# A two-stage sequence kernel on eight cores: engine orders, one-element steps, the bias split and the row layout of x and y reworked

## The chip, the cores and the metric

One Trainium2 chip, 8 cores. Each core runs the same program on one sequence of the batch and they exchange nothing. The metric is the device time of the slowest core, in microseconds (us). A measurement of this kernel can tell about 1% from no change.

## The reference, cut to what matters

```python
# x: (8, 2048, 1024) f32; one batch entry to a core
z = layernorm(x)
xn = z * rsqrt(mean(z*z) + EPS_RMS)
M = (xn @ W_m.T).reshape(B, T, 256, 2, 2)
M = M / max(norm of each 2x2, 1e-6)
S = M[t] @ M[t-1] @ ... @ M[0]           # prefix product along T
h = (S @ v).reshape(B, T, 512)
x = x + (z + out_scale * (h @ W_proj.T))
n = layernorm(x)
x = x + tanh(n @ W1 @ W2 @ W3 + bias)
```

## The kernel before

The 2048 rows of a core are worked in four pieces q of 512 rows, each of four tiles jt of 128 rows; n = 4q + jt numbers the tiles. Every engine has its own list of steps, written out by hand, and runs it strictly in that order; semaphores join them.

- **First layer, in.** Tiles of x are loaded (piece 0 by SP, four loads of 512 KB, L237; piece 1 by POOL in two halves of 1 MB, L391; pieces 2 and 3 by POOL whole, L396), all f32. The POOL queue also carries the weights, in this order: the four parts of the scan weights (L373), w1 (L376), w2 (L380), w3 (L385), each cast to bf16 on the way. Row statistics are taken by DVE for pieces 0 and 1 (`stats_in`, L1003 to L1015) and by ACT for pieces 2 and 3 (`stats_act`, L730 to L734: a copy and a square over the tile, each with a sum, and two one-element steps). The inverse roots come from POOL for piece 0 (`rstd0`, L408 and L409, two one-element powers) and from ACT for the others (`rstd`, L703, L704). `apply1` (ACT L720, DVE L1040) writes the normalized bf16 tile, PE transposes it (`turn`, L486) and ACT copies it out of PSUM (`turned_out`, L740). Piece 3 and all of the second layer are transposed by DMA instead (L279, L290).
- **Scan input.** `scan_in` (m(q, h, ep), L503; for m(0,0,0) `scan_first`, L518, in two halves) is 16 matmuls of 128x512. ACT evicts each result twice (`m_out`, L752 and L756, the square). `norm_add`, `norm_sum` (DVE L1047, L1053), `inverse` (ACT L762, L763) and `norm_mul` (DVE L1060) divide by the norm.
- **Scan.** DVE runs a tree up (`up_mul`, `up_add`) and down (`down_mul`, `down_add`), then the leaves (`leaf_mul` L1167, `leaf_add` L1172 and L1178, which counts `scan_done`); ACT's `cast` (L772) writes the other half of hT.
- **Folded weights.** fold1 (L534) and fold2 (L548), 8 blocks of 16 matmuls each, form W1 W2 W3 once; ACT evicts them (L778, L783). fold1(0) needs all of w1 and the first part of w2; fold1(2), (4), (6) the next parts. W_proj is scaled by ACT (`scale_wp`, L835) and turned by DMA on SP (`turn_wp`, L273); SP's `load_second(0)`, the second load of x (L247), stands behind these.
- **Second layer.** p(q, jt) is `proj` (L563, 8 matmuls); `residual` (DVE L1205) adds it to x with a row sum; `moments` (ACT L789 one element, L794 square with sum), `rstd2` (POOL L414, L417) and `apply2` (ACT L801, L803) normalize; f(q, jt) is `bias` (L579) and `ffn` (L590, 16 matmuls); `tanh` (L826), `last_add` (DVE L1220), `store` (SP L303).

PSUM is four pairs of banks, given out round-robin by `pe_order` (L35): the job n of that list takes pair n mod 4 and PE waits until the job four places earlier has been read. `warm` (L472) is matmuls on ones, there to occupy PE.

The bias is brought in as a row by three ACT-issued loads to partitions 0, 64 and 96 (L841), split into three bf16 parts by DVE on tiles of 1024 columns (`split_bias`, L1186 to L1198) and gathered by twelve small loads (L257).

In DRAM a row of x or y is 4 KB. Partition p of tile jt holds row 256*(jt//2) + 2p + jt%2 of its piece:

```python
    x_v = x_d.rearrange("(q jj p par) d -> q p jj (par d)", q=4, jj=2, p=128, par=2)
    def rows(d_v, q, jt):
        return d_v[q, :, jt // 2, D * (jt % 2):D * (jt % 2 + 1)]
```

## Time and profile before

| | us |
|---|---|
| time, median of 3 runs | 243.34 |
| the three runs | 243.37, 243.34, 241.56 |
| span of the profiled execution, slowest core (6) | 241.0 |
| the profiled execution's other cores | 237.6 to 240.7 |
| what lies around the span, if that execution is like the median | 2.3 |

The span runs from the first to the last instruction on a core. The profiled execution's whole time is not listed apart from its spans, so it is taken as its span and 2.3 us. PE is TensorE, DVE VectorE, ACT ScalarE, POOL GpSimd, SP SyncE; a queue name with q is the engine's DMA-issuing side. "x16" is a count of instructions.

### The profile page before, as it was taken

How to read it: one execution, taken by the hardware profiler on the slowest of the kernel's cores; microseconds unless marked ns; L12 is line 12 of the kernel's file. 1: busy time of each engine (PE TensorE's matmuls, PEld its weight loads, DVE VectorE, ACT ScalarE, POOL GpSimd, SP SyncE). 2: the span in 40 equal slices, each digit the busy share in tenths (PEclk: the TensorE clock that was granted, in tenths of full speed). 3: DMA queues.
4: the chain of work that ended last, by engine and by line, in shares of the span. 5: the costliest groups of instructions: out<-in, count | busy, mean ns of one | idle time of the engine just before them, and what ended most of it. 6: DMA issues, size and time to landing. Idle time of an engine off the chain costs nothing.

```text
span 241.0 us, 3894 instructions; the slowest of 8 cores (237.6 to 241.0 us)
## 1 busy us (share of the span) xinstructions
PE 216.7 (90%) x1151; PEld 105.3 (44%) x1170; DVE 197.3 (82%) x322; ACT 175.2 (73%) x263; POOL 42.6 (18%) x68
## 2 busy tenths in 40 slices
PE   6658399599999999999999999999988999999992
PEld 6657154244444544444444444434433444444440
DVE  0387868999769999889999999999999889786533
ACT  2065468798899999999996637956999883598631
POOL 2387002000000000000000002106641420053100
PEclk9959989889999999999999999999999999999999
DMA  5899999999994189206446999220406199939984
GB/s 70 280 182 275 173 252 261 176 173 232 274 169 81 36 156 318 53 3 124 93 90 165 315 296 353 49 48 8 81 16 117 16 343 303 304 124 238 303 289 175
DMA packets 33419, 42.27 MB, mean 175 GB/s; under 512 B 26995, under 2 KB 26995, under 8 KB 31222
## 3 DMA queue, kind: packets, MB, share of 16 engines
q1 hardware_dynamic: 29984, 25.19, 36.9%
q0 software_dynamic: 3120, 16.78, 32.1%
q8 instruction: 10, 0.16, 0.3%
q10 hardware_dynamic: 294, 0.05, 0.1%
q14 instruction: 11, 0.09, 0.1%
HBM read 35.70 MB, written 8.39 MB: 183 GB/s over the span
## 4 chain that ended last, share of the span: by engine, by line
PE 29%; ACT 24%; issue 18%; DMA 14%; DVE 10%; POOL 3%; ACTq 1%; DVEq 0%; POOLq 0%; SPq 0%
PE ps L590 13%; PE ps L503 9%; DMA ws<-w_scan 6%; DMA xnT<-w 4%; PE ps L563 4%; DMA xs<-x 3%; ACT sq L756 3%; ACT xn L732 3%; PE ps L548 3%; ACT xn L730 3%; ACT w L778 3%; DVE tmp L1085 2%; ACT xnT L740 2%; POOL r L417 1%; DVE ab L1083 1%
## 5 line engine op out<-in xcount | busy, mean ns | idle before, releaser
L503 PE MATMUL ps<-xnT,ws 128*128 128x512 bf16 x235 | 55.6, 397 | 7.2 <-DMA ws<-w_scan 3.8
L590 PE MATMUL ps<-w,xnT 128*128 128x512 bf16 x250 | 56.1, 380 | 1.3 <-issue 0.8
L503 PEld LDWEIGHTS ps<-xnT,ws 128*128 128x128 bf16 x240 | 24.0, 101 | 37.5 <-issue 12.3
L590 PEld LDWEIGHTS ps<-w,xnT 128*128 128x128 bf16 x256 | 24.3, 98 | 31.2 <-issue 3.1
L563 PE MATMUL ps<-wpb,hT 128*128 128x512 bf16 x125 | 28.6, 379 | 1.9 <-ACT bt L826 1.7
L534 PE MATMUL ps<-w,w 128*128 128x512 bf16 x125 | 27.8, 379 | 1.0 <-ACT w L778 0.8
L548 PE MATMUL ps<-w,w 128*128 128x512 bf16 x126 | 28.0, 379 | 0.3
L414 POOL TENSOR_SCALAR ve<-ss 128x1 f32<-128x1 f32 x16 | 8.3, 518 | 104.0 <-ACT xn L794 71.6
L752 ACT ACTIVATE ab<-ps 128x1024 f32<-128x1024 f32 x16 | 16.4, 1024 | 8.8 <-PE ps L503 8.7
L826 ACT ACTIVATE bt<-ps 128x1024 f32<-128x1024 f32 x15 | 15.1, 1014 | 7.3 <-PE ps L590 5.8
L563 PEld LDWEIGHTS ps<-wpb,hT 128*128 128x128 bf16 x128 | 12.4, 98 | 17.1 <-issue 2.4
L534 PEld LDWEIGHTS ps<-w,w 128*128 128x128 bf16 x128 | 12.4, 98 | 15.9 <-issue 1.3
L548 PEld LDWEIGHTS ps<-w,w 128*128 128x128 bf16 x128 | 12.4, 97 | 15.5 <-issue 0.6
L1060 DVE SCALAR_TENSOR_TENSOR ab<-sq,ab 128x2048 f32<-128x2048 f32 x8 | 18.3, 2287 | 0.8 <-ACT sq L763 0.8
L1085 DVE TENSOR_TENSOR tmp<-ab 128x1024 f32<-128x1024 f32 (+7 forms) x30 | 17.3, 577 | 0.0
L417 POOL TENSOR_TENSOR r<-ve,mhalf 128x1 f32<-128x1 f32 x16 | 16.4, 1025 | 2.7 <-POOL ve L414 0.5
L756 ACT ACTIVATE sq<-ps 128x1024 f32<-128x1024 f32 x16 | 16.4, 1026 | 0.0
L1127 DVE TENSOR_TENSOR ab<-ab,tmp 128x1024 f32<-128x1024 f32 (+6 forms) x28 | 12.9, 460 | 2.2
L1147 DVE TENSOR_TENSOR tmp<-ab,S 128x8 f32<-128x8 f32 (+6 forms) x28 | 11.8, 422 | 2.3
L1003 DVE BATCH_NORM_STATS2 bn<-xs 128x6 f32<-128x512 f32 x8 | 5.5, 684 | 10.0 <-DMA xs<-x 10.0
L720 ACT ACTIVATE xn<-xs,bxn,lnr 128x1024 bf16<-128x1024 f32 x11 | 13.1, 1238 | 0.2
L1155 DVE TENSOR_TENSOR S<-tmp 128x4 f32<-128x4 f32 (+7 forms) x32 | 10.8, 339 | 2.5 <-DVE tmp L1147 0.5
(97 smaller groups left out, 325.8 us busy)
## 6 DMA issues: line engine op xcount, KB each, us to landing
xs<-x POOLq DMA_DIRECT2D x2, 2048.0 KB, 23.8
w<-w_ffn POOLq DMA_DIRECT2D x8, 512.0 KB, 18.3
xs<-x SPq DMA_DIRECT2D x2, 2048.0 KB, 13.7
y<-xs SPq DMA_DIRECT2D x8, 512.0 KB, 3.6
xs<-x SPq DMA_DIRECT2D x4, 512.0 KB, 9.5
ws<-w_scan POOLq DMA_DIRECT2D x4, 512.0 KB, 15.6
xs<-x POOLq DMA_DIRECT2D x2, 1024.0 KB, 11.9
w<-w_ffn1t POOLq DMA_DIRECT2D x2, 1024.0 KB, 28.1
```

Of the source, the lines that this page charges most:

```text
L417: e.tensor_tensor(r2[:, n:n + 1], ve[:, n:n + 1], mhalf[:, :], OP.pow).then_inc(r2_ready, 1)
L503: mm = e.matmul(pair("m", q, h, ep)[:, 512 * e2:512 * (e2 + 1)], ws[:, job, e2, g, :], xnT[:, q % 2, g, :], start=(g == 0), stop=(g == 7))
L534: mm = e.matmul(pair("f1", eb)[:, 512 * c:512 * (c + 1)], w2[:, eb, k, :], w1[:, k, 512 * c:512 * (c + 1)], start=(k == 0), stop=(k == 7))
L548: mm = e.matmul(pair("f2", cb)[:, 512 * f:512 * (f + 1)], w12[:, k, 128 * cb:128 * (cb + 1)], w3[:, k, 512 * f:512 * (f + 1)], start=(k == ...
L563: mm = e.matmul(pair("p", q, jt)[:, 512 * c:512 * (c + 1)], hT[:, q % 2, kt, jt % 2, 128 * (jt // 2):128 * (jt // 2 + 1)], wpb[:, kt, 512 ...
L590: mm = e.matmul(pair("f", q, jt)[:, 512 * c:512 * (c + 1)], xnT[:, q % 2, g, 128 * jt:128 * (jt + 1)], w123[:, g, 512 * c:512 * (c + 1)], ...
L720: e.activation(xn1[:, jt, :], xs[:, SLOT1[q], jt, :], AF.Identity, bias=bxn[:, n:n + 1], scale=lnr[:, 1, n:n + 1]).then_inc(xn01_ready[q][ ...
L752: e.activation(ab[:, q % 2, 2 * ep:2 * ep + 2, :, h, :], src[:, :].rearrange("p (e a u) -> p e a u", e=2, a=2), AF.Copy)
L756: e.activation(sq[:, h, 2 * ep:2 * ep + 2, :], src[:, :].rearrange("p (e t) -> p e t", e=2), AF.Square).then_inc(sem_free("m", q, h, ep), 1)
L826: e.activation(bt[:, n % NBT, :], pair("f", q, jt)[:, :], AF.Tanh).then_inc(sem_free("f", q, jt), 1)
L1060: e.scalar_tensor_tensor(m, inv.unsqueeze(1).broadcast_to([128, 4, 2, 256]), 1e6, m, OP.min, OP.mult).then_inc(normed[h], 1)
L1085: return step(e.tensor_tensor(t, late[:, :, 1, :].unsqueeze(2).broadcast_to(shape), early[:, 1, :, :].unsqueeze(1).broadcast_to(shape), OP ...
```

## The change

It reorders the steps on all five engines, replaces one-element steps, splits the bias on 32 partitions of 32 columns, and lays x and y out anew in DRAM (done on the host, outside the time). The arithmetic result is the same. In words:

- DRAM rows: each tile of piece 0, and each tile of y, is a contiguous block of 512 KB; in pieces 1 to 3 of x the rows of one partition follow one another (16 KB).
- `rstd0` is one power over two elements; `stats_act` loses its two one-element steps, `moments` its one; `rstd2` gains one (the negated mean) on POOL.
- `apply1` on DVE subtracts the mean and no longer waits for the shift; ACT computes the shift for tiles 0 and 1 only.
- The twenty `warm` matmuls between the first transposes stand ahead of them; `ones` is set earlier on POOL.
- Loads on the POOL queue: x piece 1, first half; scan weights 1; x piece 1, second half; scan weights 2, 3. `load_last` (the second load of piece 3) moves from behind rstd2(9) to behind rstd2(3).
- On PE `bias(0,0)` moves ahead of proj(1,3), `bias(2,1)` ahead of proj(3,3), and the order of jobs in PSUM changes with them.

```diff
@@ -75,12 +75,12 @@
...
     sc_d = nc.dram_tensor("scale_c", [128, 8], F32, kind="ExternalInput").ap()
-    bb_d = nc.dram_tensor("bias_row", [1, 1024], F32, kind="ExternalInput").ap()
+    bb_d = nc.dram_tensor("bias_row", [32, 32], F32, kind="ExternalInput").ap()
     vi_d = nc.dram_tensor("v_init", [128, 2, 2], F32, kind="ExternalInput").ap()
...
-    y_v = y_d.rearrange("(q jj p par) d -> q p jj (par d)", q=4, jj=2, p=128, par=2)
+    tiles = [d.rearrange("(q jt p) d -> q jt p d", q=4, jt=4) for d in (x_d, y_d)]
+    x_v = x_d.rearrange("(q p jj par) d -> q p jj (par d)", q=4, jj=2, p=128, par=2)
 
     with contextlib.ExitStack() as stack:
@@ -122,11 +122,9 @@
...
-        hT_base = (nc._sbuf_addr_for_side("left") + 31) // 32 * 32
         hT = tile("hT", [128, 2, 4, 2, 256], BF16)
-        brow = nc.alloc_sbuf_tensor_at("brow", [128, 2, D], F32, offset=hT_base).ap()
-
-        bias3 = tile("bias3", [128, D], BF16)
+        brow = tile("brow", [32, 2, 32])
+        bias3 = tile("bias3", [32, 3, 32], BF16)
@@ -207,9 +206,9 @@
...
-
-            return d_v[q, :, jt // 2, D * (jt % 2):D * (jt % 2 + 1)]
+        def rows(tiled, q, jt):
+
+            return tiled[q, jt]
 
...
             def load_first(q, jt):
                 e.dma_start(out=xs[:, SLOT1[q], jt, :],
-                            in_=rows(x_v, q, jt)).then_inc(x_in[q][jt], 16)
+                            in_=rows(tiles[0], q, jt)).then_inc(x_in[q][jt], 16)
 
...
+                if q == 0:
+                    e.dma_start(out=xs[:, SLOT2[q]],
+                                in_=tiles[0][q].rearrange("jt p d -> p jt d")).then_inc(x2_in[q], 16)
+                    return
                 e.dma_start(out=piece(xs[:, SLOT2[q]] if q < 2 else xthird),
...
 
                 e.wait_ge(bias_split, 1)
-                e.wait_ge(g_step, 5)
-                for part, row in enumerate((0, 64, 96)):
+                e.wait_ge(g_step, 4)
+                for part in range(3):
                     for g in range(4):
                         c = g % 2
                         e.dma_start(out=bias2[32 * g + part:32 * g + part + 1, :],
-                                    in_=bias3[row:row + 1, 512 * c:512 * (c + 1)]).then_inc(
+                                    in_=bias3[16 * c:16 * (c + 1), part, :]).then_inc(
@@ -332,12 +335,12 @@
             turn(1, 1)
             turn(1, 2)
             turn(1, 3)
+            store(0, 0)
             turn(2, 0)
             turn(2, 1)
-            turn(2, 2)
-            store(0, 0)
             store(0, 1)
             store(0, 2)
+            turn(2, 2)
             store(0, 3)
@@ -363,7 +366,6 @@
         def pool_program(e):
             e.memset(mhalf[:, :], -0.5).then_inc(g_step, 1)
             e.memset(one[:, :], 1.0).then_inc(g_step, 1)
-            e.memset(brow[:, 0, :], 0.0).then_inc(g_step, 1)
             e.memset(ones[:, :], 1.0).then_inc(g_step, 1)
             e.memset(bias2[:, :], 0.0).then_inc(g_step, 1)
...
+                                OP.pow).then_inc(root0_ready, 1)
 
             def rstd2(n):
+                wait_read(e, "p", n // 4, n % 4)
+                e.tensor_scalar(nm[:, n:n + 1], xsum[:, n:n + 1], -1.0 / D, None,
+                                OP.mult).then_inc(v2_ready, 1)
                 e.wait_ge(sq2_ready, n + 1)
-                e.tensor_scalar(ve[:, n:n + 1], ss[:, n:n + 1], 1.0 / D, EPS_LN,
+                e.tensor_scalar(ve[:, n:n + 1], ss[:, n:n + 1], 1.0 / D ** 3, EPS_LN,
                                 OP.mult, OP.add).then_inc(v2_ready, 1)
-                e.wait_ge(v2_ready, n + 1)
-                e.tensor_tensor(r2[:, n:n + 1], ve[:, n:n + 1], mhalf[:, :],
+                e.wait_ge(v2_ready, 2 * (n + 1))
+                e.tensor_tensor(r2[:, n:n + 1], ve[:, n:n + 1], mhalf[:, 0:1],
                                 OP.pow).then_inc(r2_ready, 1)
 
 
             load_ws(0)
+            rstd0(0)
             load_first(1, 0)
-            load_first(1, 1)
-            rstd0(0)
             load_ws(1)
-            load_ws(2)
             rstd0(1)
             rstd0(2)
+            load_first(1, 1)
+            load_ws(2)
@@ -444,13 +448,13 @@
             rstd2(1)
             rstd2(2)
             rstd2(3)
+            load_last()
             rstd2(4)
             rstd2(5)
             rstd2(6)
             rstd2(7)
@@ -596,10 +600,10 @@
                 mm.then_inc(sem_full("f", q, jt), 1)
 
             warm(110)
+            warm(10)
+            warm(10)
             turn(0, 0)
-            warm(10)
             turn(0, 1)
-            warm(10)
             turn(0, 2)
...
             proj(0, 1)
             proj(0, 2)
+            fold2(5)
             proj(0, 3)
-            fold2(5)
             proj(1, 0)
             proj(1, 1)
+            fold2(6)
             proj(1, 2)
-            fold2(6)
             fold2(7)
+            bias(0, 0)
             proj(1, 3)
-            bias(0, 0)
             ffn(0, 0)
             ffn(0, 1)
             bias(0, 1)
+            proj(2, 0)
             ffn(0, 2)
@@ -706,13 +710,16 @@
...
             def shift0(jt):
 
-                e.wait_ge(lnr_ready, jt + 1)
+                e.wait_ge(root0_ready, jt + 1)
                 e.activation(bxn[:, jt:jt + 1], negm[:, jt:jt + 1], AF.Copy,
-                             scale=lnr[:, 1, jt:jt + 1]).then_inc(ln_ready, 1)
+                             scale=lnr[:, 1, jt:jt + 1]).then_inc(shift0_ready, 1)
 
             def apply1(q, jt):
                 n = 4 * q + jt
-                e.wait_ge(ln_ready, n + 1)
+                if q == 0:
+                    e.wait_ge(shift0_ready, n + 1)
+                else:
+                    e.wait_ge(ln_ready, n - 5)
                 if q > 3:
                     e.wait_ge(turned1[jt], 16 * (q - 3))
                 elif q >= 1:
@@ -727,11 +734,11 @@
...
                 src = xs[:, SLOT1[q], jt, :]
-                step(e.activation(xn[:, 2, :], src, AF.Copy, accum_out=sx[:, n:n + 1]))
-                step(e.activation(mv[:, n, 0:1], sx[:, n:n + 1], AF.Copy, scale=1.0 / D))
-                step(e.activation(xn[:, 2, :], src, AF.Square, bias=mv[:, n, 0:1], scale=-1.0,
-                                  accum_out=ssx[:, n:n + 1]))
-                e.activation(mv[:, n, 1:2], ssx[:, n:n + 1], AF.Copy, scale=1.0 / D).then_inc(mv_ready, 1)
+                step(e.activation(xn[:, 1, :], src, AF.Copy, accum_out=sx[:, n:n + 1]))
+                if n > 8:
+                    e.wait_ge(mv_ready, n - 8)
+                e.activation(xn[:, 2, :], src, AF.Square, bias=sx[:, n:n + 1], scale=-1.0 * D,
+                             accum_out=ssx[:, n:n + 1]).then_inc(mv_ready, 1)
@@ -786,13 +793,12 @@
...
                 n = 4 * q + jt
                 wait_read(e, "p", q, jt)
-                step(e.activation(nm[:, n:n + 1], xsum[:, n:n + 1], AF.Copy, scale=-1.0 / D))
                 if n == 8:
                     wait_full(e, "f2", 7)
                 elif 3 <= n < 8:
                     e.wait_ge(*turned2(n - 3))
                 e.activation(xn2(n), xslot(q, jt), AF.Square,
-                             bias=nm[:, n:n + 1],
...
-            e.wait_ge(g_step, 3)
-            for row in (0, 64, 96):
-                e.dma_start(out=brow[row:row + 1, 0, :], in_=bb_d).then_inc(bias_in, 16)
+            e.dma_start(out=brow[:, 0, :], in_=bb_d).then_inc(bias_in, 16)
             e.dma_start(out=vin[:, :, :], in_=vi_d).then_inc(vin_in, 16)
...
+            e.wait_ge(g_step, 2)
             e.activation(sx[:, 0:1], one[:, :], AF.Ln)
...
             turned_out(0, 1)
             turned_out(0, 2)
             turned_out(0, 3)
             rstd(1, 0, 2)
+            m_out(0, 0, 0)
+            m_out(0, 0, 1)
             rstd(1, 2, 4)
-            m_out(0, 0, 0)
-            apply1(1, 2)
-            m_out(0, 0, 1)
             turned_out(1, 0)
             turned_out(1, 1)
+            apply1(1, 2)
             inverse(0, 0)
+            m_out(0, 1, 0)
             turned_out(1, 2)
-            m_out(0, 1, 0)
+            turned_out(1, 3)
             m_out(0, 1, 1)
-            turned_out(1, 3)
+            stats_act(2, 0)
             inverse(0, 1)
-            stats_act(2, 0)
             stats_act(2, 1)
             m_out(1, 0, 0)
             m_out(1, 0, 1)
             m_out(1, 1, 0)
-            m_out(1, 1, 1)
             stats_act(2, 2)
             stats_act(2, 3)
+            rstd(2, 0, 4)
+            m_out(1, 1, 1)
@@ -904,79 +907,79 @@
             m_out(2, 1, 1)
             apply1(3, 0)
             apply1(3, 1)
+            inverse(2, 0)
+            inverse(2, 1)
             apply1(3, 2)
             apply1(3, 3)
+            fold2_out(0)
+            fold2_out(1)
             scale_wp(0)
-            inverse(2, 0)
-            fold2_out(0)
             scale_wp(1)
+            fold2_out(2)
             scale_wp(2)
             scale_wp(3)
-            inverse(2, 1)
             scale_wp(4)
-            fold2_out(1)
-            fold2_out(2)
+            scale_wp(5)
             fold2_out(3)
+            m_out(3, 0, 0)
+            scale_wp(6)
@@ -1009,36 +1012,48 @@
                 else:
                     e.wait_ge(mv_ready, 4 * (q - 2) + hi)
                 sl = slice(4 * q + lo, 4 * q + hi)
+                if q == 0 and lo < 2:
+                    e.tensor_scalar(negm[:, sl], mv[:, sl, 0], -1.0, None, OP.mult)
+                var, unit = (mv[:, sl, 1], 1.0) if q < 2 else (ssx[:, sl], 1.0 / D ** 3)
+                e.tensor_scalar(lnin[:, 0, sl], var, unit, EPS_LN, OP.mult, OP.add)
+                e.tensor_scalar(lnin[:, 1, sl], var, unit * (1.0 + EPS_RMS),
+                                EPS_LN * EPS_RMS, OP.mult, OP.add).then_inc(var_ready, 1)
+
+            def rooted(q, jt):
...
-                e.tensor_scalar(lnin[:, 0, sl], mv[:, sl, 1], EPS_LN, None, OP.add)
-                e.tensor_scalar(lnin[:, 1, sl], mv[:, sl, 1], 1.0 + EPS_RMS,
-                                EPS_LN * EPS_RMS, OP.mult, OP.add).then_inc(var_ready, 1)
-
-            batches = [4]
+                    return root0_ready, jt + 1
+                return lnr_ready, 1 + jt // 2 if q == 1 else 1 + q
...
+                step(e.scalar_tensor_tensor(br[:, sl], m, unit, lnr[:, 0, sl],
...
             def apply1(q, jt):
                 n = 4 * q + jt
-                e.wait_ge(ln_ready, n + 1)
+                e.wait_ge(*rooted(q, jt))
                 if q >= 1:
                     e.wait_ge(turned, n - 3)
-                e.tensor_scalar(xn1[:, jt, :], xs[:, SLOT1[q], jt, :], lnr[:, 1, n:n + 1],
-                                bxn[:, n:n + 1], OP.mult, OP.add).then_inc(xn01_ready[q][jt], 1)
+                e.tensor_scalar(xn1[:, jt, :], xs[:, SLOT1[q], jt, :], mv[:, n, 0:1],
+                                lnr[:, 1, n:n + 1], OP.subtract, OP.mult).then_inc(
+                                    xn01_ready[q][jt], 1)
...
-                    e.wait_ge(bias_in, 48)
-                    done["bias", i] = step(e.tensor_copy(bias3[:, :], bias))
+                    e.wait_ge(bias_in, 16)
+                    done["bias", i] = step(e.tensor_copy(bias3[:, 0, :], bias))
...
                 e.wait_ge(v_step, done["bias", i - 1])
                 if i == 1:
-                    done["bias", i] = step(e.tensor_tensor(rest[64:, :], bias[64:, :], bias3[64:, :],
-                                                           OP.subtract))
+                    done["bias", i] = step(e.tensor_tensor(rest, bias, bias3[:, 0, :], OP.subtract))
                 elif i == 2:
-                    done["bias", i] = step(e.tensor_copy(bias3[64:, :], rest[64:, :]))
+                    done["bias", i] = step(e.tensor_copy(bias3[:, 1, :], rest))
@@ -1224,23 +1237,21 @@
             stats_in(0, 1, 2)
             stats_in(0, 2, 3)
             stats_in(0, 3, 4)
+            apply1(0, 2)
+            residual_factors(0)
             split_bias(0)
-            apply1(0, 2)
             apply1(0, 3)
-            residual_factors(0)
             stats_in(1, 0, 2)
-            stats_in(1, 2, 4)
-            stats_out(1, 0, 2)
-            stats_out(1, 2, 4)
             apply1(1, 0)
             split_bias(1)
+            split_bias(2)
             apply1(1, 1)
-            split_bias(2)
+            stats_in(1, 2, 4)
+            stats_out(1, 2, 4)
+            apply1(1, 3)
+            norm_add(0, 0)
             split_bias(3)
-            norm_add(0, 0)
             norm_sum(0, 0)
-            apply1(1, 3)
-            split_bias(4)
             norm_mul(0, 0)
...
+            norm_sum(1, 0)
             up_mul(0, 4)
-            norm_add(1, 1)
             up_add(0, 4)
+            stats_in(2, 0, 4)
...
             up_add(0, 6)
-            norm_sum(1, 1)
             up_mul(0, 7)
             up_add(0, 7)
             up_mul(0, 8)
+            norm_add(1, 1)
             up_add(0, 8)
             start(0)
...
             up_add(2, 6)
             up_mul(2, 7)
-            norm_sum(3, 0)
             up_add(2, 7)
+            norm_add(3, 1)
+            residual(0, 0)
             up_mul(2, 8)
...
-            residual(1, 1)
             down_mul(2, 3)
             down_add(2, 3)
             down_mul(2, 2)
             down_add(2, 2)
+            residual(1, 2)
             down_mul(2, 1)
             down_add(2, 1)
-            residual(1, 2)
@@ -1427,19 +1439,19 @@
             down_add(3, 2)
             down_mul(3, 1)
             down_add(3, 1)
+            last_add(0, 3)
             leaf_mul(3)
             leaf_add(3)
-            last_add(0, 3)
@@ -1510,6 +1522,19 @@
             "w_ffn1t": np.ascontiguousarray(w1t), "w_ffn2": np.ascontiguousarray(w2),
             "w_ffn3": np.ascontiguousarray(w3), "scale_c": sb, "bias_row": bb,
             "v_init": vi, "ident": idm}
+
+
+def rows_in(x):
+
+    t = x.reshape(4, 2, 128, 2, D)
+    first = t[0].transpose(0, 2, 1, 3).reshape(512, D)
+    rest = t[1:].transpose(0, 2, 1, 3, 4).reshape(1536, D)
+    return np.ascontiguousarray(np.concatenate([first, rest]))
+
+
+def rows_out(y):
+
+    return y.reshape(4, 2, 2, 128, D).transpose(0, 1, 3, 2, 4).reshape(T, D)
 
 
 def kernel(L0_attn_x, L0_attn_W_m, L0_attn_v_vec, L0_attn_W_proj,
```

## Rows read from the trace of the kernel before

**Rows 1.** The page, part 1: busy us (share of the span) xinstructions.

```profile
PE 216.7 (90%) x1151; PEld 105.3 (44%) x1170; DVE 197.3 (82%) x322; ACT 175.2 (73%) x263; POOL 42.6 (18%) x68
```

**Rows 2.** Timeline of PE, core 6: start us, us busy, what, [idle before <-releaser].

```profile
21.02 3.66 PE L518 MATMUL ps<-xnT,ws 128*128 128x256 bf16 x32
28.50 5.08 PE L503 MATMUL ps<-xnT,ws 128*128 128x512 bf16 x15 [3.82 <-DMA ws<-w_scan]
...
45.12 15.66 PE L503 MATMUL ps<-xnT,ws 128*128 128x512 bf16 x63 [2.84 <-ACT xnT L740]
60.62 17.43 PE L534 MATMUL ps<-w,w 128*128 128x512 bf16 x78
...
207.52 7.07 PE L563 MATMUL ps<-wpb,hT 128*128 128x512 bf16 x32
...
226.30 10.31 PE L590 MATMUL ps<-w,xnT 128*128 128x512 bf16 x47 [0.16 <-issue]
```

**Rows 3.** Timeline of PE, core 7, same columns.

```profile
20.35 6.08 PE L518 MATMUL ps<-xnT,ws 128*128 128x256 bf16 x32
```

**Rows 4.** Core 7, 21 to 24 us: length, PE busy (x), granted clock (1.00 is 2.4 GHz).

```profile
core 7: us, PE busy (x), PEclk, DMA share, GB/s
21.00:24.00 3.00, 3.00 (x16) 0.50 1.03 158
```

**Rows 5.** Lines that issue loads on the POOL queue, core 6: issue, time to landing.

```profile
L373 POOL DMA_DIRECT2D ws<-w_scan x3: 548/577/577, 12.8 to 19.1; - x3
...
DMA to landing us min/median/max: 15.4/15.8/17.7
...
L391 POOL DMA_DIRECT2D xs<-x x2: 542/546/551, 10.7 to 11.2; - x2
...
DMA to landing us min/median/max: 10.4/11.9/13.4
...
L380 POOL DMA_DIRECT2D w<-w_ffn x1: 558/558/558, 22.8 to 22.8; - x1
...
DMA to landing us min/median/max: 33.2/33.2/33.2
```

**Rows 6.** The line of the second x loads, the first of them, core 6.

```profile
L247 SPq DMA_DIRECT2D xs<-x x1: 532/532/532, 127.9 to 127.9; - x1
...
DMA to landing us min/median/max: 10.9/10.9/10.9
```

**Rows 7.** Timeline, first 20 us: first a row of core 2, then three of core 6.

```profile
7.94 0.69 DVE L1003 BATCH_NORM_STATS2 bn<-xs 128x6 f32<-128x512 f32 x1 [7.94 <-DMA xs<-x]
...
9.43 0.69 DVE L1003 BATCH_NORM_STATS2 bn<-xs 128x6 f32<-128x512 f32 x1 [9.43 <-DMA xs<-x]
...
11.73 0.59 POOL L408 TENSOR_TENSOR lnr<-lnin,mhalf 128x1 f32<-128x1 f32 x1
...
19.62 0.81 DVE L1040 TENSOR_SCALAR xn<-xs,lnr,bxn 128x1024 bf16<-128x1024 f32 x1 [0.90 <-ACT bxn L710]
```

**Rows 8.** Timeline of DVE, core 6, chosen steps of the scan and the residual.

```profile
47.83 2.29 DVE L1060 SCALAR_TENSOR_TENSOR ab<-sq,ab 128x2048 f32<-128x2048 f32 x1 [0.41 <-ACT sq L763]
...
62.92 1.23 DVE L1047 TENSOR_TENSOR sq<-sq 128x1024 f32<-128x1024 f32 x1 [1.19 <-ACT sq L756]
...
141.11 1.28 DVE L1205 SCALAR_TENSOR_TENSOR xs<-xs,s,ps 128x1024 f32<-128x1024 f32 x1
...
159.33 1.27 DVE L1205 SCALAR_TENSOR_TENSOR xs<-xs,s,ps 128x1024 f32<-128x1024 f32 x1
...
203.37 1.23 DVE L1178 TENSOR_TENSOR hT<-tmp 128x1024 bf16<-128x1024 f32 x1
```

**Rows 9.** Groups by line: xcount | busy us, mean ns | idle before, releaser.

```profile
L740 ACT ACTIVATE xnT<-ps 128x1024 bf16<-128x1024 bf16 x12 | 11.7, 1025 | 0.2 <-issue 0.2
...
L1220 DVE SCALAR_TENSOR_TENSOR xs<-xs,br,bt 128x1024 f32<-128x1024 f32 x8 | 10.0, 1280 | 0.0
...
L789 ACT ACTIVATE nm<-xsum 128x1 f32<-128x1 f32 x16 | 3.1, 193 | 6.0 <-DVE xs L1205 3.7 <-DVE xlast L1205 1.8 <-DVE xthird L1205 0.6
```

193 lines of the change are left out of this document (92 added, 101 removed), and 20 rows, old and new, of the table order.

## The prediction

> **What bounds the kernel now.** I read the page first: PE is busy 90% of the span [rows 1], so a gain can only come from the tenth in which it isn't, from matmuls at the lower clock, or from what lies ahead of and behind its stream. Then the timeline of PE on core 6, the slowest. The reader is to see in it that work runs in long unbroken blocks from 60.62 us on, and that the losses stand ahead of that [rows 2]: 3.82 us of waiting for the second part of the scan weights, 2.84 us of waiting for `turned_out`, and after each of the two waits matmuls that take double time. The size of that: the four m(1) jobs are 64 matmuls from 45.12 to 60.62, 15.5 us; at the pace of fold1 (80 matmuls in 17.43 us, 0.216 each, two records missing) they would take 13.8, so 1.7 us is lost. m(0,0,1), 16 matmuls from 28.50, would take 3.5 and its busy row says 5.08: 1.4 us. The last ffn ends at 226.30 + 10.31 = 236.6; the 4.4 us behind it (last tanh, last add, last store) the change leaves alone.
>
> Then the loads, since the first of these waits is one. On the POOL queue they land in the order of issue. From [rows 5]: x(1) first half 10.7 + 10.4 = 21.1, second half 11.2 + 13.4 = 24.6, scan weights 1 at 12.8 + 15.4 = 28.2, part 2 at 13.3 + 17.7 = 31.0, part 3 at 19.1 + 15.8 = 34.9, first part of w2 at 22.8 + 33.2 = 56.0. Last the timeline of DVE: its scan is a second chain nearly as long as PE's. Scan 3 ends at 203.37 + 1.23 = 204.6 [rows 8] and p(3,0), which needs it and `cast(3)`, starts at 207.52 [rows 2]: PE can be pulled in by about 2.8 us there for nothing, further only if DVE comes along.
>
> **The head.** POOL's two powers for tile 0 become one: 0.59 us less [rows 7], less again by 0.3 as the x loads no longer stand ahead. The tile's transposes start 0.8 us earlier. What starts the scan input is tile 3, whose `apply1` on DVE runs at 19.62 [rows 7]; it no longer waits behind ACT's shift, a second power and the 1024-column bias copy, and I put it at 18.2, 1.4 earlier: the statistics of tile 3 end at 17.0 on either kernel, since the four tiles are already there and DVE needs 1.88 for each; then come apply1(0,2), 0.81, and the residual factors, which wait for POOL's last root at 17.9. Its transposes then end at 19.9 and `scan_first` starts there, not at 21.02.
>
> The twenty warm matmuls move ahead of the first transposes. PE then has nothing from about 10.3 to 13.8 and little until 19.9. Core 7 shows the price: there the granted clock is 0.50 in 21 to 24 us [rows 4], the level of 1.2 GHz, and `scan_first` takes 6.08 us [rows 3] where core 6 takes 3.66 [rows 2]. I take 6.0, so it ends at 25.9. The bounds are 3.7 (clock kept) and 6.1. This costs nothing by itself as long as the weights land no earlier than that, which is what the next edit brings.
>
> The Trainium skill says of this, in TensorE: Matmul & The Clock Gate, Part 1, that the throttled state is the default and that activity releases it; it speaks against taking the warm matmuls out from between the transposes. By that rule the estimate is the 6.0 taken here; if the clock were held it would be 3.7, and as the weights wait ends last either way the sum would move by 1.2 us at most, for that matmul block alone. That the trace agrees is seen on core 7, at 6.08.
>
> Scan weights 1 now stand ahead of x(1), second half. One 1 MB half takes 24.6 - 21.1 = 3.5 us, so the weights land at 28.2 - 3.5 = 24.7 and that half at 28.2. m(0,0,1) starts at 25.9, right behind `scan_first`, at the higher clock, and ends at 29.4 instead of about 33.4. Parts 2 and 3 land as before: m(0,1,0) waits for 31.0 to 31.3, m(0,1,1) ends at 34.9 + 3.5 = 38.4. Transposes of tiles 6 and 7 and two `turned_out` of 1.03 us [rows 9] put m(1,0,0) at 40.9, against 45.12: 4.2 us. The other road to the same point is x(1), second half, at 28.2, then statistics, ACT's rstd, which now holds up the ACT queue and with it turned_out(1,0) and (1,1), apply1(1,2), inverse(0,0) and an eviction: it too comes out at 40 to 41. The wait of PE shrinks to 1.5 us, and as I expect the clock to stay up, m(1) takes 13.8: it ends at 54.7, 5.9 us earlier than 60.62. But fold1(0) needs w2 at 56.0. So the lead is **4.6 us**, set by the loads.
>
> **Moves counted at nothing.** `ones` is set 0.9 us earlier, so the 130 warm matmuls end at about 10.3, ahead of the first tile's transposes at 13.8. The three bias loads on ACT's queue become one and no longer wait for the memset; nobody is waiting there before 9 us. The twelve loads that gather the bias move to after 60 us, on a queue of SP with nothing behind them that is due before 84, and bias(0,0) wants them at 155. `load_last` goes out at about 164 instead of 189; rstd2(4) to (9) now stand behind it and its wait for scan 2, but tile (1,0) is wanted by PE only at 180. It takes the load of 2 MB out of the stretch in which the DMA transposes of piece 2 run, worth at most the 0.3 that PE waits for one of them; I count nothing. store(0,0) to (0,2) stand earlier in SP's list, ahead of turn(2,0) to (2,2), whose readers come at 192 and later; last_add(0,2) is done at about 191, so this is the one of them that could hold a transpose up, by less than 1 us.
>
> **Small steps and the bias.** Each `moments` loses a one-element ACT step of 0.19 us [rows 9] plus its wait, each `stats_act` two such: 8 x 0.5 + 16 x 0.3 = 9 us less in ACT's queue. ACT isn't what PE waits for after 60 us, so I count it at nothing in the sum; its cover is used up if ACT falls behind, for which this is the margin. POOL gets 16 steps, each done while ACT squares the tile (1.15 us): nothing, and at the price of a contended power 0.6 each if that cover were gone. The bias copies on DVE drop from 1024 columns to 32, some 3.7 us less, all ahead of 40 us where DVE waits for others anyway: nothing in the sum.
>
> **DVE's lead.** norm_mul(0,1), at 47.83 now [rows 8], comes behind inverse(0,1), which ACT reaches only after evicting m(0,1,1) (two passes of 1.0 behind turned_out(1,3) at 40.8: 42.7), one `stats_act` (2.5) and its own two passes (1.4): 46.7, a lead of only 1.1. norm_add(1,1) moves behind up_mul(0,8), so its wait of 1.19 [rows 8] goes, and another of 0.5: lead 2.8 to 2.9. From there to scan 3 DVE is busy nearly throughout. The new order puts last_add(0,3), 1.28 us [rows 9], ahead of leaf_mul(3). Scan 3 so ends at 204.6 - 2.9 + 1.2 = 202.9, and p(3,0) starts at 202.7 to 203 (`cast` needs only the first half of leaf_add): 4.6 earlier than 207.52.
>
> **Between.** PE is ahead of DVE now, and every place where it takes a PSUM pair that a DVE step must empty can stall. I went through them. f2(4) needs fold2_out(0), which stands behind inverse(2,0) and so behind norm_sum(2,0), moved back to after down_add(1,2): about 1.4 us at 114. bias(0,0) now stands ahead of p(1,3) and takes the pair of p(1,2), read by residual(1,2). That residual starts at 159.33 [rows 8]; ahead of down_mul(2,1) and with DVE's lead it ends at 160.6 - 2.0 - 2.9 + 0.2 = 155.9, against PE at 154.9: 1 us. bias(1,0) waits for residual(2,1): 1 us; bias(1,1) 0.7. These eat PE's lead down to DVE's and are not added to it. At p(3,0) both are 4.6 ahead.
>
> **The end.** last_add(1,0), (1,1), (1,2) and residual(3,0), (3,1) stand in a row behind leaf_add(3): 202.8 + 3 x 1.22 + 2 x 1.22 = 208.9, and bias(2,1), now ahead of p(3,3), waits for the last of them: PE would be there at 207.9, so 1.0 us is given back, less the 0.6 of small gaps that the present tail has. Net **4.2 us**: last ffn at 232.4, span 236.8.
>
> **Layout.** The packets stay rows of 4 KB for the tiles of piece 0 and the stores, so I count it at nothing. The first tile is read at 9.43 on core 6 and at 7.94 on core 2 [rows 7]; were it the layout that holds core 6 back, all loads would move up by up to 1.5 us. On the other side the second load of piece 0 goes over to 4 KB rows (the rival below). I take nothing, and keep +1.5 and -1.5.
>
> **Sum.** 241.0 - 4.2 = 236.8, with 2.3 around the span **239.1 us**, against the median of 243.34.
>
> **The rivals.** *DVE gets no lead* (0.13): the norm of m(0,1) still waits for ACT and the two waits come back elsewhere. PE then meets DVE at every pair; p(3,0) can start at 204.6 + 1.2 + 0.2 = 206, 1.5 earlier, of which the wait at bias(2,1) takes 0.5: 242.3. For it: DVE is busy 82% and hardly ever idle after 85 us; against: its waits at 47 and 62.9 are in plain sight. *The layout helps* (0.15): the first tile at 7.94 on every core, the loads with it; f2, the folds and DVE move up by 1.5: 237.6. *The second x load is late* (0.08), the one on the other side: `load_second(0)` lands 10.9 us after its issue [rows 6]. In the new order scale_wp(7) stands behind m_out(3,0,0), so the issue is at 126.6 and the landing at 137.5, while residual(0,0), now ahead of up_mul(2,8), is reached at 139.2 (141.11 in [rows 8], less the lead, plus norm_add(3,1)). If 4 KB rows halve its pace or it shares the queue evenly with the load behind it, it lands at 145 to 148 and holds the whole of scan 2 and 3: from 143.4 on the gain is gone, and at 147 the time is 239.1 + 7.8 - 1 = 246. *The clock stays down longer* (0.14): PE's waits of 1.5 at 40, 1.4 at 114 and 1 at 155 each bring on the lower level as the one of 2.84 does now, 1.7 us each. Of the first all but 0.4 is hidden behind w2 at 56.0, of the second 1.0 behind the wait at bias(0,0), of the third 1.0 behind that at bias(1,0): 0.4 + 0.7 + 0.7 = 1.8, so 240.9. For it: two waits of the present trace are followed by double times; against: both were of 2.8 us and more.
>
> **Numbers.** Forecast as worked out 0.50, layout 0.15, clock 0.14, no lead 0.13, late load 0.08. A measurement of this kernel can tell about 1%, 2.4 us, so faster is below 240.9: all of the layout case, 0.9 of the forecast, half of the clock case, little of the rest: 0.66. Slower, above 245.8: 0.06. Within 1%: 0.28. The range of 8 in 10 runs from 236.4 to 242.9.
>
> **What would show it.** In the new profile: scan weights 1 land near 24.7 and PE's wait for them is under 1 us; `scan_first` takes 6 us at the 0.50 clock; m(1,0,0) starts near 41 and no matmul of m(1) is at double time; fold1(0) at 56, on a load; bias(0,0) and bias(2,1) wait for DVE by about 1 us; p(3,0) near 203; the tail behind the last ffn still 4.4. The forecast is wrong if the wait ahead of m(1,0,0) is still near 3 us, if residual(0,0) waits for its load, or if PE reaches p(3,0) after 205.

## The result and the profile after

The changed kernel takes **238.94 us** (median of 4 runs, 238.58 to 239.4) against 243.36 (4 runs, 241.56 to 243.39) of the kernel before on the same chip: ratio 0.9841, 95% interval 0.9811 to 0.9871. The forecast was 239.1, range 236.4 to 242.9. The profiled execution took 239.4, its cores' spans run from 234.1 (core 3) to 237.8 us (core 1); before they ran from 237.6 to 241.0. Executions in which one die ran slow at a lower granted clock, or that end over 1.5% above the fastest of their kernel, are left out of every median, mean over executions and ratio below.

The timeline of PE on core 1, now the slowest, answers to [rows 2] (start us, us busy, what, idle before and its releaser):

```profile
18.03 1.01 PE L490 MATMUL ps<-ident_sb,xn 128*128 128x128 bf16 x8 [0.74 <-DVE xn L1054]
18.84 5.18 PE L522 MATMUL ps<-xnT,ws 128*128 128x256 bf16 x32
23.86 3.62 PE L507 MATMUL ps<-xnT,ws 128*128 128x512 bf16 x16
...
29.71 7.07 PE L507 MATMUL ps<-xnT,ws 128*128 128x512 bf16 x32 [1.35 <-DMA ws<-w_scan]
...
39.41 13.97 PE L507 MATMUL ps<-xnT,ws 128*128 128x512 bf16 x64 [1.73 <-ACT xnT L747]
...
113.71 3.61 PE L552 MATMUL ps<-w,w 128*128 128x512 bf16 x16 [1.85 <-ACT w L790]
...
156.25 0.40 PE L583 MATMUL ps<-bias,ones 32*128 32x512 bf16 x4 [1.45 <-DVE xs L1218]
165.77 0.40 PE L583 MATMUL ps<-bias,ones 32*128 32x512 bf16 x4 [0.39 <-DVE xs L1218]
180.87 0.40 PE L583 MATMUL ps<-bias,ones 32*128 32x512 bf16 x4 [0.79 <-DVE xthird L1218]
185.21 3.61 PE L594 MATMUL ps<-w,xnT 128*128 128x512 bf16 x16 [0.38 <-DMA xnT<-xn]
203.96 5.34 PE L567 MATMUL ps<-wpb,hT 128*128 128x512 bf16 x24 [0.44 <-ACT hT L780]
209.70 0.40 PE L583 MATMUL ps<-bias,ones 32*128 32x512 bf16 x4 [0.40 <-DVE xlast L1218]
```

Of the two large waits of the head, the one for the second part of the scan weights has moved and shrunk: m(0,0,1) follows `scan_first` without one, and 1.35 us stand ahead of m(0,1,0). The one ahead of m(1,0,0) is down from 2.84 to 1.73 us, and m(1) has no double times. New are 1.85 us at f2(4) for ACT's eviction (L790), and small waits for DVE's residuals (L1218) from 156 us on. Core 6, on which the forecast was worked out, has its marks earlier still:

```profile
17.81 5.45 PE L522 MATMUL ps<-xnT,ws 128*128 128x256 bf16 x32
...
37.81 13.97 PE L507 MATMUL ps<-xnT,ws 128*128 128x512 bf16 x64 [1.73 <-ACT xnT L747]
54.39 4.13 PE L538 MATMUL ps<-w,w 128*128 128x512 bf16 x12 [2.60 <-DMA w<-w_ffn]
```

The timeline of DVE on core 0 and then core 1, first tile, answers to the first two rows of [rows 7], which stood at 7.94 and 9.43:

```profile
4.65 0.69 DVE L1006 BATCH_NORM_STATS2 bn<-xs 128x6 f32<-128x512 f32 x1 [4.65 <-DMA xs<-x]
```

```profile
6.47 0.69 DVE L1006 BATCH_NORM_STATS2 bn<-xs 128x6 f32<-128x512 f32 x1 [6.47 <-DMA xs<-x]
...
138.82 1.28 DVE L1218 SCALAR_TENSOR_TENSOR xs<-xs,s,ps 128x1024 f32<-128x1024 f32 x1 [1.24 <-DMA xs<-x]
```

The last of these is residual(0,0), which before waited for nothing; its load, the row that answers to [rows 6] (line, issue, then time to landing), core 1:

```profile
L247 SPq DMA_DIRECT2D xs<-x x1: 522/522/522, 126.3 to 126.3; - x1
DMA to landing us min/median/max: 12.4/12.4/12.4
```

Last the windows of DVE's scans 2 and 3 on core 1, from one leaf_add to the next: length, then PE, PEld, DVE, ACT and POOL busy, clock, DMA share, GB/s. Before, then after:

```profile
120.08:163.81 43.73, 43.13 (x203) 19.20 (x202) 41.54 (x65) 28.43 (x44) 6.58 (x9) 1.00 0.60 175
163.81:202.10 38.29, 36.54 (x178) 15.77 (x177) 35.56 (x60) 31.75 (x50) 13.28 (x17) 1.00 0.62 151
```

```profile
118.14:164.32 46.18, 43.84 (x205) 19.40 (x203) 42.15 (x67) 32.11 (x45) 6.65 (x12) 1.00 0.73 180
164.32:203.56 39.24, 37.64 (x181) 16.00 (x179) 36.53 (x59) 26.04 (x39) 18.89 (x25) 1.00 0.57 146
```

Core 1 reaches scan 2 1.9 us early and leaves scan 3 1.5 us late: 2.45 are lost in scan 2, 0.95 in scan 3. To see this for all cores, here are marks taken from each core's timeline and averaged over the eight (the tail is the span less the end of the last matmul). This table carries most of what follows. Each row is one execution; before and after ran on one chip, the others on the chip of their set (below), so the row of before is compared with them only across chips.

| mean of 8 cores, us | first tile read | m(1,0,0) | scan 0 ends | scan 2 ends | scan 3 ends | p(3,0) | last matmul ends | tail | span |
|---|---|---|---|---|---|---|---|---|---|
| before | 8.66 | 43.56 | 83.78 | 164.74 | 203.01 | 205.82 | 234.91 | 4.52 | 239.43 |
| after | 5.63 | 38.64 | 80.27 | 162.88 | 202.13 | 202.53 | 232.08 | 4.11 | 236.19 |
| after_again | 5.96 | 38.44 | 80.08 | 162.55 | 201.79 | 202.19 | 231.73 | 4.14 | 235.88 |
| layout_undone | 8.02 | 39.30 | 80.95 | 163.02 | 202.28 | 202.68 | 232.23 | 5.73 | 237.96 |
| layout_alone | 6.16 | 41.49 | 81.38 | 162.27 | 200.57 | 203.29 | 232.38 | 4.00 | 236.38 |
| weights_late | 5.94 | 39.64 | 81.27 | 163.68 | 202.92 | 203.32 | 232.87 | 4.15 | 237.01 |
| x_undone | 8.61 | 40.05 | 81.70 | 163.90 | 203.14 | 203.54 | 233.09 | 4.10 | 237.19 |
| y_undone | 6.03 | 39.03 | 80.69 | 163.32 | 202.57 | 202.96 | 232.51 | 6.06 | 238.57 |
| both_late | 6.25 | 39.16 | 80.81 | 163.30 | 201.55 | 202.36 | 232.24 | 4.23 | 236.47 |
| late_spread | 6.02 | 39.08 | 80.72 | 162.81 | 201.07 | 201.85 | 231.72 | 4.17 | 235.89 |
| tail_back | 5.96 | 38.42 | 80.07 | 161.82 | 200.07 | 200.88 | 230.72 | 4.24 | 234.96 |
| tile_loads | 5.82 | 38.35 | 79.99 | 160.93 | 199.17 | 199.98 | 229.82 | 4.09 | 233.91 |
| small_back | 5.91 | 39.08 | 81.31 | 163.43 | 202.70 | 203.09 | 232.65 | 4.12 | 236.76 |
| warm_between | 5.85 | 38.44 | 80.09 | 162.82 | 202.06 | 202.46 | 232.01 | 4.23 | 236.24 |

### The profile page after: what moved, and what is told of

Same layout as the page of the kernel before. It is cut to its first block, busy times and chain, and to the rows that moved or that the text cites. A ratio compares the mean times of both kernels' runs of the same rounds, so it can differ in the third digit from the quotient of the medians.

```text
span 237.8 us, 3877 instructions; the slowest of 8 cores (234.1 to 237.8 us)
## 1 busy us (share of the span) xinstructions
PE 215.8 (91%) x1170; PEld 104.8 (44%) x1170; DVE 193.5 (81%) x319; ACT 168.5 (71%) x229; POOL 44.2 (19%) x79
## 4 chain that ended last, share of the span: by engine, by line
DVE 36%; issue 24%; DMA 15%; PE 13%; ACT 6%; SPq 3%; DVEq 1%; POOL 1%; ACTq 0%; POOLq 0%
DMA xs<-x 9%; PE ps L594 9%; DMA ws<-w_scan 6%; DVE tmp L1162 6%; DVE tmp L1100 5%; DVE ab L1098 4%; DVE S L1170 3%; PE ps L507 3%; DVE ab L1142 3%; DVE tmp L1182 3%; SPq L276 3%; DVE P L1098 2%; DVE xs L1218 2%; ACT wstage L841 1%; DVE xs L1233 1%
## 5 line engine op out<-in xcount | busy, mean ns | idle before, releaser
L594 PE MATMUL ps<-w,xnT 128*128 128x512 bf16 x256 | 56.8, 379 | 0.4 <-DMA xnT<-xn 0.4
L507 PE MATMUL ps<-xnT,ws 128*128 128x512 bf16 x240 | 52.6, 379 | 3.1 <-ACT xnT L747 1.7
L507 PEld LDWEIGHTS ps<-xnT,ws 128*128 128x128 bf16 x240 | 23.4, 98 | 31.0 <-issue 3.4
L552 PE MATMUL ps<-w,w 128*128 128x512 bf16 x128 | 28.4, 379 | 2.3 <-ACT w L790 2.3
L538 PE MATMUL ps<-w,w 128*128 128x512 bf16 x128 | 28.3, 379 | 1.3 <-DMA w<-w_ffn 1.3
L552 PEld LDWEIGHTS ps<-w,w 128*128 128x128 bf16 x128 | 12.4, 98 | 17.8 <-issue 3.2
L415 POOL TENSOR_SCALAR nm<-xsum 128x1 f32<-128x1 f32 x16 | 7.4, 463 | 67.5 <-DVE xs L1218 55.0
L418 POOL TENSOR_SCALAR ve<-ss 128x1 f32<-128x1 f32 x16 | 11.7, 734 | 23.3 <-ACT w L800 12.4
L747 ACT ACTIVATE xnT<-ps 128x1024 bf16<-128x1024 bf16 x12 | 12.1, 1021 | 5.5 <-PE ps L490 5.5
L800 ACT ACTIVATE xn<-xs,xsum 128x1024 bf16<-128x1024 f32 x8 | 9.1, 1139 | 8.0 <-DVE xs L1218 7.0
```

The lines of the kernel that those rows point to most:

```text
L507: mm = e.matmul(pair("m", q, h, ep)[:, 512 * e2:512 * (e2 + 1)], ws[:, job, e2, g, :], xnT[:, q % 2, g, :], start=(g == 0), stop=(g == 7))
L538: mm = e.matmul(pair("f1", eb)[:, 512 * c:512 * (c + 1)], w2[:, eb, k, :], w1[:, k, 512 * c:512 * (c + 1)], start=(k == 0), stop=(k == 7))
L552: mm = e.matmul(pair("f2", cb)[:, 512 * f:512 * (f + 1)], w12[:, k, 128 * cb:128 * (cb + 1)], w3[:, k, 512 * f:512 * (f + 1)], start=(k == ...
L594: mm = e.matmul(pair("f", q, jt)[:, 512 * c:512 * (c + 1)], xnT[:, q % 2, g, 128 * jt:128 * (jt + 1)], w123[:, g, 512 * c:512 * (c + 1)], ...
```

## The experiments

Three sets of four kernels, each set on a chip of its own with the kernel before timed between them: before was 242.26 us (241.47 to 243.96) in the first set, 243.29 (from 241.62) in the second, 241.78 (from 241.28) in the third. Ratios are to that.

### First set: the layout against the orders

**after_again** is the changed kernel unedited. **layout_undone** is the changed kernel with x and y in the old order of rows:

```diff
-    x_v = x_d.rearrange("(q p jj par) d -> q p jj (par d)", q=4, jj=2, p=128, par=2)
+    x_v = x_d.rearrange("(q jj p par) d -> q p jj (par d)", q=4, jj=2, p=128, par=2)
...
-            return tiled[q, jt]
+            return tiled[q, :, jt // 2, D * (jt % 2):D * (jt % 2 + 1)]
```

**layout_alone** is the kernel before with the opposite edit and nothing else. **weights_late** is the changed kernel with the second x(1) load ahead of scan weights 1; two of POOL's power steps, rstd0(1) and (2), move behind the loads with it:

```diff
             load_first(1, 0)
-            load_ws(1)
-            rstd0(1)
-            rstd0(2)
             load_first(1, 1)
+            load_ws(1)
             load_ws(2)
+            rstd0(1)
+            rstd0(2)
```

> The changed kernel as it is, beside the three others on the same chip. 238.9 us, 0.984 of before. It is the mark for the three others of this call: their differences are read against it.

> The changed kernel with the rows of x and y in DRAM as before (and the second load of piece 0 in 8 KB rows again). Theory A, the prediction's main case: the layout does nothing, 238.9 us, and the first tile is still read near 6.5 us. Theory B, from the new trace (the first tile is read at 6.5 us where it was 8 to 9.4, the 4 KB packets ahead of it take 160 to 280 ns where they took 250 to 530): the layout brings the first tile 2 to 3 us forward and 1.5 to 2 us of it reach the end: 240.5 to 241 us, first tile read after 8 us.

> The kernel before with the layout of x and y alone. Theory A: 243.4 us. Theory B: the loads start faster, tiles, scan weights and DVE's scan come 1.5 to 2.5 us sooner, and PE can be pulled in by up to 2.8 us at p(3,0): 241 to 242 us.

> The changed kernel with scan weights 1 again behind the second half of x(1) on the POOL queue. If the order of these loads is what the head gains by (prediction): PE waits some 3 us for the weights behind scan_first, the lower clock follows, m(1,0,0) starts 1 to 3 us later: 240 to 241 us. If only DVE's chain counts and w2 gates fold1(0) in any case: within 0.4 us of after_again.

Measured: after_again 239.34 us, ratio 0.988 (0.9841 to 0.992); layout_undone 241.75, 0.9974 (0.9953 to 0.9996); layout_alone 240.09, 0.99 (0.9864 to 0.9935); weights_late 239.96, 0.9909 (0.9877 to 0.9942). The gain of the whole change is 2.9 us here where the first measurement had 4.4; the intervals overlap.

The layout that the prediction counted at nothing is worth 241.75 - 239.34 = 2.4 us on top of the orders, and 2.2 us (242.26 - 240.09) by itself. All the orders, steps and bias edits together bring 0.5 us without it (0.1 to 1.1 by the interval of the ratio) and 0.75 on top of it (240.09 - 239.34, with overlapping intervals). The mean of the eight spans, over all executions of the set, says the same: before 238.40, layout_undone 237.82, layout_alone 236.39, after_again 235.89, so the layout is worth 1.9 to 2.0 and the orders 0.5 to 0.6.

Where the orders' gain goes is seen in the pair of one chip that differs by them alone, layout_alone and after_again in the table. They bring m(1,0,0) forward by 3.05 us and the end of scan 0 by 1.30; scan 2 then ends 0.28 and scan 3 1.22 later than without them, and p(3,0), which had slack behind scan 3, starts 1.10 and the last matmul ends 0.65 earlier. In layout_undone another part is lost behind the last matmul: its tail is 5.73 us where before has 4.52. weights_late waits 1.1 to 2.5 us for the weights behind `scan_first` (expected some 3) and puts m(1,0,0) 1.2 us later, and that stays to the last matmul (232.87 against 231.73): this move is worth about 1.1 of span, 0.6 us of time with overlapping intervals.

### Second set: which half of the layout, and where the lead of DVE goes

**x_undone** and **y_undone** undo the layout for one of the two tensors. **both_late** puts three orders back as they were before:

```diff
-            bias(0, 0)
             proj(1, 3)
+            bias(0, 0)
...
-            bias(2, 1)
             proj(3, 3)
+            bias(2, 1)
...
-            last_add(0, 3)
             leaf_mul(3)
             leaf_add(3)
+            last_add(0, 3)
```

**late_spread** adds to it that DVE's residuals of scan 2 no longer stand in pairs, and that residual_factors(3) stands alone between two scan steps:

```diff
-            residual(0, 0)
             up_mul(2, 8)
-            residual(0, 1)
-            residual(0, 2)
+            residual(0, 0)
             up_add(2, 8)
...
             down_mul(2, 8)
+            residual(0, 1)
             down_add(2, 8)
             down_mul(2, 7)
+            residual(0, 2)
...
```

> The changed kernel with x in the old order of rows (first tiles and second loads read every other row, second load of head 0 in 8 KB pieces) and y in the new one. Beside the changed kernel at 239.3 and the one with both orders old at 241.9. Theory A (all of the layout's 2.6 us comes from the first tile of x, which DVE reads at 7.0 to 8.6 instead of 4.7 to 6.7 us): 241.5 to 242.2, the time from the last matmul to the end of the span stays at 4.0 to 4.3 us. Theory B (the lead of the first tile is given back by scan 3, where the two kernels' scans ended at 202.4 and 202.1 on average, and the rest comes from the stores, whose tail was 5.7 against 4.1 us): 239.6 to 240.3, tail 4.0 to 4.3.

> The changed kernel with y stored in the old order (every other row of 8 KB) and x in the new one. Theory A (the stores do nothing): 239.2 to 239.6, tail after the last matmul 4.0 to 4.3 us, first tile read at 4.7 to 6.7. Theory B (the strided stores land late on some cores): 240.3 to 241.2, tail 4.5 to 6.5 us on at least four cores, the last store's landing 3 to 5 us instead of 2.3 to 2.8.

> The changed kernel with last_add(0,3) behind leaf_add(3), as before, and bias(0,0) behind proj(1,3), bias(2,1) behind proj(3,3), as before. Theory (DVE and PE pace each other from the residuals on; the wait of 1.3 to 1.5 us of bias(0,0) and the 1.28 us of last_add(0,3) ahead of the leaves are what the orders lose): scan 3 ends 1.0 us earlier (38.3 us after scan 2 instead of 39.2), bias(0,0) waits under 0.2 us, p(3,0) starts 0.7 to 1.3 earlier, 238.2 to 238.8. Rival (PE has the same work whichever order, the waits only move to the next buffer that DVE frees): within 0.3 us of the changed kernel's 239.3.

> The kernel both_late with the residuals of heads 0 and 1 spread one between two steps of scan 2 again (residual(0,0) behind up_mul(2,8) instead of ahead of it). Theory (two independent residuals in a row leave the dependent scan step to wait: DVE idles 2.79 us in scan 2 of the changed kernel against 2.19 before, and residual(0,0) waits for load_second(0) up to 1.3 us): scan 2 takes 44.2 instead of 44.8 us on undisturbed cores and no core over 44.8, 0.5 to 1.0 us below both_late. Rival (idle of DVE there is covered by PE, whose projections have to end first): no difference to both_late.

Measured: x_undone 240.39 us, 0.9892 (0.9848 to 0.9937); y_undone 241.84, 0.994 (0.991 to 0.997); both_late 239.53, 0.9847 (0.9799 to 0.9895); late_spread 238.91, 0.9806 (0.9765 to 0.9847).

Theory B holds for x and y: with the new orders, the larger part of the layout is in the stores. Taking back that of x alone is not clear of noise in time (0.9892 against 0.9841 and 0.988 of the changed kernel). y_undone was a little slower than expected, its tail 5.8 to 6.4 us on every core. The windows of core 0 show it (columns as above), of x_undone (stores contiguous) and then of y_undone (stores of every other row), whose last matmuls end within 0.3 us of each other:

```profile
228.00:232.00 4.00, 3.95 (x19) 1.84 (x19) 1.29 (x1) 1.57 (x2) 0.00 (x0) 1.00 1.05 364
232.00:236.00 4.00, 2.46 (x12) 0.91 (x10) 2.74 (x3) 1.38 (x3) 0.00 (x0) 1.00 0.57 227
```

```profile
228.00:232.00 4.00, 3.95 (x19) 1.79 (x19) 1.32 (x2) 1.43 (x2) 0.00 (x0) 1.00 1.06 251
232.00:236.00 4.00, 2.14 (x10) 0.78 (x8) 2.71 (x3) 1.20 (x2) 0.00 (x0) 1.00 1.04 331
```

In 228 to 232 the DMA engines are full in both (last column but one), yet move 364 against 251 GB/s, though the rows stored are 4 KB in both. The backlog is cleared in the next 4 us (1.04 against 0.57 of the engines' time), and the last store waits in it. The views of the DMA issues of core 0 (KB, median us to landing), x_undone and y_undone:

```profile
y<-xlast SPq DMA_DIRECT2D x3, 512.0 KB, 4.9
y<-xlast SPq DMA_DIRECT2D x2, 256.0 KB, 2.4
```

```profile
y<-xlast SPq DMA_DIRECT2D x3, 512.0 KB, 6.6
y<-xlast SPq DMA_DIRECT2D x2, 256.0 KB, 4.0
```

A rule of the Trainium skill bears on this, in DMA: Bandwidth & Descriptors, Latency and other measured facts: the HBM row pitch at large powers of two lowers the rate of copies, full at 512 KiB or nearly so and halved at 4 MiB, and its remedy is padding or contiguous tiles. Carried on to smaller pitches it would let one of 8 KB, as here, cost nothing; the rows above disagree for stores under load, while its remedy, contiguous tiles, agrees. Why a pitch of 8 KB costs so much here isn't shown.

both_late: scan 3 takes 38.21 us on core 1 (163.28 to 201.49) instead of 39.24, and bias(0,0) waits for nothing, as the theory said; but the time is the rival's, 239.53. The expected 0.7 to 1.3 shrank on the way: p(3,0) starts 39.06 us behind scan 2 instead of 39.65 (means of the table), because PE isn't there earlier, and from p(3,0) to the last matmul it takes 29.88 instead of 29.55, as a later bias now waits 0.52 us for ACT. late_spread is 0.6 us below both_late, within the expected 0.5 to 1.0 and with overlapping intervals. In it scan 2 on core 3 is back at 44.12 us, with DVE idle 2.37 where the changed kernel has 44.82 and 2.79:

```profile
117.10:161.22 44.12, 44.12 (x208) 19.70 (x206) 41.75 (x67) 32.75 (x45) 6.14 (x12) 1.00 0.70 189
```

Part of the theory held, that undisturbed cores need 44.1 to 44.2; that no core takes over 44.8 didn't: on core 5 scan 2 took 47.14, as residual(0,0) waited 2.96 us for the second x load. That core ended last, at 239.1.

### Third set: that load, and two things counted at nothing

**tail_back** is late_spread with bias(3,0) behind ffn(2,3) again. **tile_loads** is tail_back with the second load of head 0 cut into its four tiles, which the new layout makes contiguous blocks:

```diff
-                    e.dma_start(out=xs[:, SLOT2[q]],
-                                in_=tiles[0][q].rearrange("jt p d -> p jt d")).then_inc(x2_in[q], 16)
+                    for jt in range(4):
+                        e.dma_start(out=xs[:, SLOT2[q], jt, :],
+                                    in_=rows(tiles[0], q, jt)).then_inc(x2_tile[jt], 16)
...
-                if jt == 0:
+                if q == 0:
+                    e.wait_ge(x2_tile[jt], 16)
+                elif jt == 0:
```

**small_back** is the changed kernel with 32 one-element steps of ACT back (two in each `stats_act`, not shown here, and one in each `moments`), and **warm_between** has warm(10) behind turn(0,0) and behind turn(0,1):

```diff
                 wait_read(e, "p", q, jt)
+                step(e.activation(nb[:, n:n + 1], xsum[:, n:n + 1], AF.Copy, scale=-1.0 / D))
```

```diff
-            warm(10)
-            warm(10)
             turn(0, 0)
+            warm(10)
             turn(0, 1)
+            warm(10)
```

> The kernel late_spread with bias(3,0) behind ffn(2,3), as before. In late_spread bias(3,0) waits 0.70 to 0.74 us for ACT's read of ffn(2,0)'s partner in every core, with nothing for PE to do meanwhile. Theory (the last 30 us are PE's, each wait of PE there is on the end): p(3,0) to the last matmul's end 29.1 instead of 29.86 us, 0.5 to 0.75 us below late_spread. Rival (the wait moves to the next buffer, since ACT's tanh is what frees it): 29.6 to 29.9, no difference.

> The kernel tail_back with the second load of head 0 issued as four loads of one tile each, and each residual waiting for its own tile. In the changed kernel the single 2 MB load lands 12.1 to 12.4 us after its issue on cores 0 and 1 and 8.4 to 9.1 on cores 3 and 5; residual(0,0) waits 0.4 to 1.34 us for it on the cores that end last, none on those that end first. Theory (this wait is what the slowest cores lose): the first tile lands within 6 us of its issue, residual(0,0) waits on no core, every core's scan 2 takes 44.0 to 44.3 us, 0.8 to 1.5 us below tail_back. Rival (the loads share the engines and all four tiles land together at 11 to 12 us; or the slowest cores are slow for what comes ahead): no difference to tail_back.

> The changed kernel with ACT's one-element steps back: two in each of the eight stats_act and one in each of the sixteen moments (their results unused where POOL or DVE now forms them). Theory of the prediction (ACT has slack there, the steps are worth nothing): within 0.2% of the changed kernel. Rival (ACT's queue paces the heads through m_out, fold1_out and fold2_out, where PE waits 1.6 to 2.0 us for the weights at 113): 0.5 to 1.5 us slower, the wait at 113 grows by 0.5 or more.

> The changed kernel with ten warming matmuls between turn(0,0) and turn(0,1) and ten behind it, as before. Theory (the clock comes up by its own activity; PE waits 1.5 to 2.4 us between the first transposes anyway, and 10 matmuls at 0.07 us each fit in): no difference, scan_first starts at the same time, low clock from 14.6 to 22 us as in the changed kernel. Rival (without them the clock falls at 14.6; with them it stays high): scan_first at full clock, 3 to 3.6 instead of 5.2 us, 0 to 2 us saved at the head and under 0.5 us of it left at the end.

Measured: tail_back 237.86 us, 0.9829 (0.9798 to 0.9861); tile_loads 236.64, 0.9773 (0.9741 to 0.9805); small_back 239.57, 0.9897 (0.9864 to 0.993); warm_between 239.25, 0.9882 (0.9844 to 0.9921).

tail_back is the rival's: 29.84 us from p(3,0) to the end, as in late_spread's 29.87; the wait moves on to the next bias, 0.52 to 0.72 us. tile_loads bears out that the load costs time. residual(0,0) waits for a load on no core; in tail_back it did on four, by up to 1.00 us. On core 0 the four tiles land 5.2 to 9.2 us after their issues:

```profile
L249 SPq DMA_DIRECT2D xs<-x x4: 415/479/1422, 126.8 to 128.3; - x4
DMA to landing us min/median/max: 5.2/7.4/9.2
```

Scan 2 takes 43.8 us on every core, scan 3 38.3, both as before the change, and the kernel is 1.2 us faster than tail_back (all its executions, up to 236.87, below all of tail_back's, from 237.65) and faster than both kernels of this case: 236.64 against 241.78 of before on its chip. The wait isn't all of it: scan 2 is also 0.3 us shorter on the cores that waited for nothing in tail_back (44.1 there), and what brings that isn't shown.

small_back: measured 239.57, 0.2 us above after_again's 239.34 on another chip and 0.17% by ratio, within the expected 0.2%; against the first measurement's ratio, 0.9841, it is 0.56%. On its own chip warm_between, in time the changed kernel again, is 0.3 us faster (239.25) and 0.55 in the mean span over its executions (236.48 against 235.93). The rival's place was wrong: the wait for the weights near 113 us doesn't grow (1.35 us on core 0, where the changed kernel has 1.98). But ACT does fall behind elsewhere: fold1 waits 1.05 us at 72 to 75 us on six cores (0.41 at most in the changed kernel), f2(6) 1.09 on core 0 (was 0.41), and the mean span of the profiled execution is 0.6 to 0.9 longer, of which 0.4 to 0.6 stands at m(1,0,0) already. Whether the steps are worth nothing or up to some 0.6 us isn't settled.

warm_between: no difference in time, as expected, but not for the reason given. `scan_first` is back at the pace of [rows 2] on cores 2, 3, 4 and 6 and near it on 7 (3.87), which is what the rival said of the clock; on cores 0, 1 and 5 it still takes 4.50 to 5.43 us. On core 6 it reads so, and in 18 to 21 us the granted clock is 1.00 where the changed kernel has 0.50:

```profile
18.13 3.70 PE L522 MATMUL ps<-xnT,ws 128*128 128x256 bf16 x32
22.63 1.67 PE L507 MATMUL ps<-xnT,ws 128*128 128x512 bf16 x7 [0.81 <-DMA ws<-w_scan]
```

PE then waits 0.81 us for the scan weights instead, so the low clock is hidden behind loads, and m(1,0,0) comes at 38.44 against 38.64. The Trainium skill's rule in TensorE: Matmul & The Clock Gate, Part 1, that activity releases the throttled state, agrees with the five cores. The other three, and core 7 of before, where the same warm matmuls stood and the clock was 0.50 [rows 4], show that these twenty don't always suffice.

## Why the prediction was right, and where it wasn't

The number was right; the split of it wasn't, and that the errors cancelled is luck. The prediction took 4.2 us from the orders and **nothing from the layout**. On one chip the layout is worth 2.2 to 2.4 us and the orders 0.5 to 0.75. A third term helped: what lies around the span was put at 2.3 us and is 1.6 after the change (239.4 - 237.8; 1.5 to 1.7 in all four executions). The span of the slowest core itself was forecast at 236.8 and is 237.8, or 237.4 in the mean of the four. And one of the signs that were to show the forecast wrong came true: residual(0,0) waits for its load on five of eight cores, 0.17 to 1.34 us.

- **Head, and the move of the weights: right in kind, the size near.** On the old layout m(1,0,0) comes 4.26 us earlier than before (43.56 to 39.30), predicted 4.2; x_undone has 3.5 (40.05). Both compare across chips; the pair on one chip, layout_alone and after_again, has 3.05. `scan_first` takes 4.81 to 5.80 us on the eight cores of the changed kernel, predicted 6.0. m(1) takes 13.97, predicted 13.8, and fold1(0) waits for w2 as said, but at 54.4 on core 6 rather than 56.0. With the layout the lead is 4.9.
- **Layout: the step that failed.** "The packets stay rows of 4 KB" is true, and the conclusion from it false. The rival "the layout helps" had the sign but placed it only in the first tile, at 7.94; that is now read at 4.65 to 6.47. With the new orders this is worth 1.0 us at the last matmul (x_undone against the changed kernel), 0.8 us of time by the same sum as follows, less than such a sum can tell. The stores, which no rival named, are worth 1.9 (y_undone's ratio less the mean of 0.9841 and 0.988, of 243). With the old orders it is the other way: of the 2.0 us by which layout_alone's mean span is shorter, the tail has 0.5 (4.52 to 4.00), so some 1.5, an estimate from these two, stand ahead of it.
- **A move that the prediction didn't weigh: the stores of piece 2.** It went through the stores of piece 0 only; store(2,0) to (2,2) now stand behind turn(3,3). Before, with strided stores too, the four go out over 5.2 us and the tail is 4.52; in y_undone and layout_undone they go out over 2 us and the tail is 6.06 and 5.73. That their bunching makes the backlog is argued from this; it wasn't tried. Here is core 0, before and then y_undone:

```profile
L303 SPq DMA_DIRECT2D y<-xthird x4: 386/526/767, 221.3 to 226.5; - x4
```

```profile
L311 SPq DMA_DIRECT2D y<-xthird x4: 384/661/1145, 223.2 to 225.1; - x4
```

- **DVE's lead: near at scan 0, mis-sized after it.** Predicted 2.8 to 2.9, measured 2.83 on the old layout across chips (83.78 to 80.95), 2.1 in x_undone, and 1.30 for the orders on one chip. last_add(0,3) costs 1.0, predicted 1.2. Missed was scan 2: 44.8 us instead of 43.75 even where no load is late (core 3, 44.82 against 43.75). DVE is busy 0.5 us longer there, of which the two steps of residual_factors(3) are 0.33, and idle 0.6 longer; taking the pairs apart brings 0.7 back (44.12). The dependent small steps show what a neighbour hides: without one, DVE idles 0.1 us ahead of each; with one it starts at once (before, core 3, then after, core 3):

```profile
143.77 0.16 DVE L1155 TENSOR_TENSOR S<-tmp 128x4 f32<-128x4 f32 x1
144.03 0.19 DVE L1147 TENSOR_TENSOR tmp<-ab,S 128x16 f32<-128x16 f32 x1
144.14 1.28 DVE L1205 SCALAR_TENSOR_TENSOR xs<-xs,s,ps 128x1024 f32<-128x1024 f32 x1
```

```profile
139.87 0.17 DVE L1162 TENSOR_TENSOR tmp<-ab,S 128x8 f32<-128x8 f32 x1
140.14 0.17 DVE L1170 TENSOR_TENSOR S<-tmp 128x4 f32<-128x4 f32 x1
140.41 0.19 DVE L1162 TENSOR_TENSOR tmp<-ab,S 128x16 f32<-128x16 f32 x1
```

  Of a lead of 3.5 at scan 0, 0.9 is left at scan 3, where 1.7 was forecast. It costs less than it seems because before the change PE came to p(3,0) 2.8 us behind scan 3, and now comes 0.4 behind: p(3,0) starts 3.3 us earlier (205.82 to 202.53), predicted 4.6, of which the orders by themselves are 1.10 on one chip.
- **Second x load: the rival of the slower side, true in kind, at 1.2 us instead of 7.** It had the landing at 137.5, or at 145 to 148 if the pace halved, and the residual at 139.2. On core 1 the load lands at 138.7 and DVE is there at 137.58, so it waits 1.24 us. The 4 KB rows didn't halve its pace: the eight cores' landings take 8.4 to 12.4 us from issue, 10.8 in the mean, against 8.9 to 11.8 and 10.5 before. The three cores that end last all wait for it; in tile_loads, where none does, the spans lie within 2.0 us of each other instead of 3.7.
- **Between: right in kind, sizes off by up to 0.5.** On core 1 f2(4) waits 1.85 (1.4 predicted), bias(0,0) 1.45 (1), bias(1,0) 0.79 (1), bias(1,1) 0.48 on cores 2 to 7 (0.7). The 0.39 at bias(0,1) wasn't forecast.
- **The end: right in kind.** bias(2,1) waits 0.40, predicted 1.0, and another 0.44 goes on the cast. The last ffn of core 6, the slowest before, ends at 231.2, predicted 232.4, but that of core 1, the slowest now, at 233.5; the tail is 4.1, predicted 4.4.
- **Small steps and warm matmuls at nothing: not contradicted.** small_back leaves room for some 0.6 us, and warm_between shows no difference.
- **Clock: as forecast on six cores.** On cores 2 and 6 it fell once more, behind the wait for w2 near 54 us; neither is the slowest core.
- **The chances.** Those listed for faster add up to 0.67 and a little more, not 0.66; nothing hangs on it.

## What to carry to other kernels

Don't count a layout by its packet size alone; look at whether the rows of one DMA lie side by side. In this kernel, at full queues, stores of the same 4 KB rows moved 251 or 364 GB/s, and what sat last in such a queue paid for it. A right total doesn't bear out its terms: undo each of them by itself, on one chip with the kernel before. When two engines run neck and neck, price a change on both chains up to where they next meet; a lead of one is worth only what the other also has. And when a block becomes contiguous, try cutting its load into the pieces that its readers wait for; here it was worth 1.2 us.

## Unexpected in the hardware

- **One core of each pair first.** With contiguous tiles the first tile is read at 4.65, 6.47, 6.38, 4.98, 6.46, 5.01, 4.67 and 6.43 us on cores 0 to 7: in each pair (0 and 1, 2 and 3, ...) one core near 5 and the other 1.3 us or more later, and so in each of the eleven executions with the new x that were profiled, with either core first. On the old layout (before, layout_undone, x_undone) it was 7.03 to 9.93, and the two cores of a pair differ by anything from 0.07 to 2.6. The late core stays late: in tile_loads the pairs end at 235.2 and 233.2, 233.6 and 234.7, 234.1 and 233.2, 234.1 and 233.2. The Trainium skill says in HBM Reference, Specifications (TRN2), that the two cores of a pair share their memory's bandwidth; that is in keeping with it, but why one of them goes first, and whether the sharing is what costs the other its 1.5 us, is open.
- **The clock and waits.** On core 6 PE stood 2.60 us ahead of fold1(0) and the matmuls behind it ran slow; here are the windows of core 6. Waits of 1.73, 1.85 and 1.45 us in the same kernel left it at 1.00 on core 1, but so did one of 2.29 us on core 3, while in warm_between the clock fell behind waits of 1.97 and 1.96 near 113 us on cores 4 and 7 and not behind 1.96 on core 5. The length of a wait alone doesn't decide it; what else does is open.

```profile
52.00:55.00 3.00, 0.61 (x3) 0.32 (x4) 2.90 (x4) 2.70 (x6) 0.00 (x0) 1.00 1.04 199
55.00:58.00 3.00, 3.00 (x10) 1.14 (x9) 2.79 (x7) 0.87 (x2) 0.00 (x0) 0.60 1.05 288
```
